# A decoder layer's opening: nested norms in closed form, one scaling moved to the last quad, projections and values in another order

## The edit

The variance of the first norm's result follows from the first variance `v` alone, so the two standard deviations are taken in one step: sqrt(v + eps) for the first norm and sqrt((1 + eps) v + eps^2) for both norms together. The opening spreads and applies only the second. The first norm's own result, needed again after attention, is scaled in the last quad, with its four spreads among that quad's steps. The order of projections, norms of chunks 2 and 3, values and maxima is new, as are the order of loads and of GpSimd's first instructions, and ScalarE takes a square root at its very start.

```diff
-        ln1 = Norm(0, nrm, None, 0, res, lambda c: c, ("out", "scaled"))
+        ln1 = Norm(0, nrm, None, 0, res, lambda c: (0, 1, 4, 4)[c], ("out", "scaled"),
+                   scratch=prob[:]...)
...
-        QK_TILES = [(c, t) for c in range(2) for t in (2, 0, 3, 1)] \
+        QK_TILES = [(c, t + m) for m in range(KT) for c in range(2) for t in (2, 0)] \
...
         def _(sp):
             for c in range(NCH):
-                if c == 1:
-                    sp.wait_ge(c_in, 16 * 4)
                 sp.dma_start(nrm[...], a["xT"][...]).then_inc(x_in[c], 16)
-            sp.dma_start(w3[:], a["wqkv"]).then_inc(w_in3, 16)
+                if c == 1:
+                    sp.dma_start(w3[:], a["wqkv"]).then_inc(w_in3, 16)
...
         def _(act):
-            for t, n in ((vec[:], "vec"), (ident[:], "ident"), (caus_f[:], "causal"), (mean_w[:], "mean_w")):
+            act.dma_start(mean_w[:], a["mean_w"]).then_inc(mean_in, 16)
+            act.dma_start(vec[:], a["vec"]).then_inc(vec_in, 16)
+            for t, n in ((ident[:], "ident"), (caus_f[:], "causal")):
...
-            def second_deviation(c):
-                act.wait_ge(v2, c + 1)
-                act.activation(sd[:, c % 2, 1, :], sd[:, c % 2, 1, :], ACT.Sqrt, bias=v_("eps")).then_inc(sd2, 1)
+            def both_deviations(c):
+                act.wait_ge(ln1.var, c + 1)
+                if c >= 2:
+                    act.wait_ge(ln1.rs, c - 1)
+                act.activation(sd[:, c % 2, 1, :], bank(ln1.bank(c), TPC), ACT.Sqrt, bias=v_("eps_twice"), scale=1 + EPS)
+                act.activation(sd[:, c % 2, 0, :], bank(ln1.bank(c), TPC), ACT.Sqrt, bias=v_("eps")).then_inc(ln1.sd, 1)
...
+            act.activation(sd[:, 0, 0, 0:1], v_("eps"), ACT.Sqrt)
             square(ln1)(0)
-            deviation(ln1)(0)
+            both_deviations(0)
             square(ln1)(1)
-            second_deviation(0)
-            deviation(ln1)(1)
-            second_deviation(1)
+            both_deviations(1)
             first_bias(0)
...
         def _(dve):
+            def invert_both(c):
+                dve.wait_ge(ln1.sd, c + 1)
+                dve.reciprocal(rs1[:, c], sd[:, c % 2]).then_inc(ln1.rs, 1)
+
             def scale_twice(c):
                 dve.wait_ge(ln1.bc, c + 1)
+                dve.wait_ge(vec_in, 16)
+                for k in range(KT):
+                    dve.scalar_tensor_tensor(nrm[:, k, cols_of(c)], res[:, k, cols_of(c)], v_("g_attn", k),
+                                             bank(ln1.bank(c)), ALU.mult, ALU.mult).then_inc(ln1.scaled, 1)
+
+            def scale_once(c):
+                dve.wait_ge(xl_bc, c + 1)
                 for k in range(KT):
                     at = res[:, k, cols_of(c)]
-                    dve.tensor_tensor(at, at, bank(ln1.bank(c)), ALU.mult).then_inc(rs2, 1)
-                dve.wait_ge(rs2, 2 * c + 2)
-                for k in range(KT):
-                    dve.scalar_tensor_tensor(nrm[:, k, cols_of(c)], res[:, k, cols_of(c)], v_("g_attn", k), bank(4),
-                                             ALU.mult, ALU.mult).then_inc(ln1.scaled, 1)
+                    dve.tensor_tensor(at, at, bank(5 + c % 3), ALU.mult).then_inc(xl_scaled, 1)
...
             for u in range(SUNITS):
                 maximum(0, u)
+                if u == 0:
+                    total_squares(ln1)(2)
                 if u == 1:
-                    invert_second(2)
-                    total_squares(ln1)(3)
-                if u == 3:
-                    scale_twice(2)
...
+                    total(ln1)(3)
+                if u == 3:
+                    invert_both(2)
+                if u == 4:
+                    scale_twice(2)
+                if u == 7:
+                    center(ln1)(3)
+                if u == 8:
+                    total_squares(ln1)(3)
+                if u == 11:
+                    invert_both(3)
+                if u == 13:
                     scale_twice(3)
...
+            for c in range(NCH):
+                scale_once(c)
...
         def _(pe):
+            def spread(columns, at):
+                for t in range(TPC):
+                    mm = pe.matmul(bank(at)[:, t * P:(t + 1) * P], columns[:, t:t + 1].to_broadcast([P, P]), ident[:],
+                                   start=True, stop=True)
+                return mm
+
+            def spread_twice(c):
+                pe.wait_ge(ln1.rs, c + 1)
+                spread(rs1[:, c, 1], ln1.bank(c)).then_inc(ln1.bc, 1)
+
+            def spread_once(c):
+                if c >= 3:
+                    pe.wait_ge(xl_scaled, 2 * (c - 3) + 2)
+                spread(rs1[:, c, 0], 5 + c % 3).then_inc(xl_bc, 1)
...
             def values_of(u):
-                pe.wait_ge(ln1.out, 2 * NCH)
+                pe.wait_ge(ln1.out, 2 * (u // 2) + 2)
...
             mean(ln1)(0)
             mean(ln1)(1)
+            pe.wait_ge(c_in, 16 * 2)
             variance(ln1)(0)
+            spread_twice(0)
             variance(ln1)(1)
-            spread_out(ln1)(0)
-            mean(ln1)(2)
-            spread_out(ln1)(1)
             qk_projection(0, 2)
+            spread_twice(1)
             qk_projection(0, 0)
-            variance(ln1)(2)
-            qk_projection(0, 3)
-            mean(ln1)(3)
-            qk_projection(0, 1)
+            mean(ln1)(2)
             qk_projection(1, 2)
             unit(0, 0)
             unit(0, 1)
             qk_projection(1, 0)
-            spread_out(ln1)(2)
-            variance(ln1)(3)
-            for u in range(2, 6):
+            variance(ln1)(2)
+            for u in range(2, SUNITS):
                 unit(0, u)
-            qk_projection(1, 3)
-            qk_projection(1, 1)
-            for u in range(6, SUNITS):
-                unit(0, u)
-                if u == 9:
-                    spread_out(ln1)(3)
-                if u % 3 == 2 and u // 3 in range(4, 12):
-                    values_of(u // 3 - 4)
+                if u == 4:
+                    spread_twice(2)
+                if u == 5:
+                    values_of(0)
+                if u == 7:
+                    mean(ln1)(3)
+                if u == 8:
+                    qk_projection(0, 3)
+                if u == 10:
+                    values_of(1)
+                    variance(ln1)(3)
+                if u == 12:
+                    qk_projection(0, 1)
+                    spread_twice(3)
+                if u in (15, 18):
+                    values_of(u // 3 - 3)
+                if u in (21, 24):
+                    qk_projection(1, (3, 1)[u // 3 - 7])
+                if u in (27, 30):
+                    values_of(u // 3 - 5)
+            values_of(6)
             for u in range(LEAD):
                 if u == 1:
                     turn(0)
+                    values_of(7)
                 unit(1, u)
...
                     if qk_tile_of(n, s):
                         qk_projection(*qk_tile_of(n, s))
+                    if n == XQUADS - 1 and s % 2 == 0 and s < 2 * NCH:
+                        spread_once(s // 2)
```

More of the change, by code:

```diff
@@ L50 @@
                   ("g2", 2), ("b2", 2), ("ffb1", FT), ("ffb2", 2), ("xbq", 2), ("xbk", 2), ("xbo", 2),
-                  ("eps", 1), ("hmask", P // HD), ("jmask", 2)]:
+                  ("eps", 1), ("eps_twice", 1), ("hmask", P // HD), ("jmask", 2)]:
     VEC[_name] = (sum(n for _, n in VEC.values()), _n)
@@ L109, in layer @@
         xrow_max = sb("xrow_max", [P, 2, 32])
+        rs1 = xrow_max[:, 0, 0:NCH * 2 * TPC].rearrange("p (c w t) -> p c w t", c=NCH, w=2)
         s_w3 = ExitStack()
@@ L230, in layer @@
         res1, res2, res4, res5 = sem("res1"), sem("res2"), sem("res4"), sem("res5")
-        ln1 = Norm(0, nrm, None, 0, res, lambda c: c, ("out", "scaled"))
+        ln1 = Norm(0, nrm, None, 0, res, lambda c: (0, 1, 4, 4)[c], ("out", "scaled"),
+                   scratch=prob[:].rearrange("p a b c n -> p (a b c n)").rearrange("p (k t) -> p k t", k=KT))
         ln2 = Norm(1, res, res1, 1, nrm, lambda c: 5 + c % 2, ("scaled",), "g1",
@@ L237, in layer @@
                    late=lambda c: (7, 3, 3, 3)[c])
-        rs2, r1sq, v2, sd2, xl_ready, b1_set = [
-            sem(n) for n in ("rs2", "r1sq", "v2", "sd2", "xl_ready", "b1_set")]
+        xl_bc, xl_scaled, b1_set, mean_in, vec_in = [
+            sem(n) for n in ("xl_bc", "xl_scaled", "b1_set", "mean_in", "vec_in")]
         qk_ps, qk_hi, qk_raw, qk_lo, v_ps, v_done, keys_one = [
@@ L474, in _ @@
             for c in range(NCH):
+                sp.dma_start(nrm[:, :, c * CH:(c + 1) * CH], a["xT"][:, :, c * CH:(c + 1) * CH]).then_inc(x_in[c], 16)
                 if c == 1:
-                    sp.wait_ge(c_in, 16 * 4)
-                sp.dma_start(nrm[:, :, c * CH:(c + 1) * CH], a["xT"][:, :, c * CH:(c + 1) * CH]).then_inc(x_in[c], 16)
-            sp.dma_start(w3[:], a["wqkv"]).then_inc(w_in3, 16)
+                    sp.dma_start(w3[:], a["wqkv"]).then_inc(w_in3, 16)
             def load_k1(n, done, at):
```

(110 more changed lines are left out.)

## The program it belongs to

```python
xl = (x - mean(x)) / sqrt(var(x) + 1e-5)                       # first norm, no gain
xn = (xl - mean(xl)) * rsqrt(var(xl) + 1e-5) * g_attn + b_attn # second norm, of the first one's result
q, k, v = split(xn @ qkv_w + qkv_b)                            # 16 heads of 16
attn = softmax(causal(q @ k.T / 4)) @ v
h = xl + attn @ out_w + out_b                                  # xl comes back here
...                                                            # norm, 8-step scan, norm, GELU block
x = x + layer(xl)
x = x + cross_attention(norm(x), ctx)                          # 77 keys
x = x + tree_ffn(norm(x))                                      # 8 trees of 255 nodes
```

## Where the time went without the edit

| what | before |
|---|---|
| median time | 923.31 us (922.53 to 925.67) |
| profiled execution: its own time, span | 923.5 us, 921.8 us |
| busy share of the span: TensorE, VectorE, ScalarE, GpSimd | 95%, 63%, 53%, 19% |
| TensorE busy in 0 to 20 us, 20 to 40 us | 8.24 us, 17.95 us |
| TensorE busy in 40 to 50, 50 to 60, 60 to 70, 70 to 80 us | 8.66, 6.44, 9.29, 10.00 us |
| granted TensorE clock in 25 to 30 and 60 to 70 us (1.00 around them) | 0.66, 0.66 |
| TensorE, VectorE and ScalarE busy in 325 to 360 us | 33.29, 10.42, 22.34 us |

### One profiled run, no edit

One profiled execution on the slowest core, in us unless ns is written; L12 is line 12 of the kernel. 1 busy time (PEld: TensorE's weight loads), 2 busy tenths in 40 slices (PEclk: granted clock), 3 DMA queues, 4 the chain that ended last, 5 costly groups with the idle time before them and its releaser, 6 DMA issues. The chain is left out here.

```text
span 921.8 us, 11158 instructions
## 1 busy us (share of the span) xinstructions
PE 875.4 (95%) x3905; PEld 534.9 (58%) x3920; DVE 580.0 (63%) x872; ACT 491.6 (53%) x711; POOL 175.9 (19%) x206
## 2 busy tenths in 40 slices
PE   4879999999999999999999999998988999999998
PEld 3556555555555434544446778764434777777775
DVE  3568766766877606668879774464454576565554
ACT  2433566666655675666657565536446533535332
POOL 9411233233223221000002540000013710000000
PEclk9989999999999999999999999997797999999999
DMA  4041251451473215200000000113455400000000
GB/s 140 13 80 34 48 94 33 86 93 33 86 128 58 50 17 181 99 1 0 1 0 16 7 1 0 35 40 80 94 118 112 134 0 24 1 7 18 0 24 24
DMA packets 21880, 46.28 MB, mean 50 GB/s; under 512 B 7897, under 2 KB 10841, under 8 KB 21441
## 3 DMA queue, kind: packets, MB, share of 16 engines
q1 hardware_dynamic: 19136, 43.17, 20.9%
q10 hardware_dynamic: 2080, 1.27, 0.6%
q0 software_dynamic: 608, 1.12, 0.5%
HBM read 17.03 MB, written 2.29 MB: 21 GB/s over the span
## 5 line engine op out<-in xcount | busy, mean ns | idle before, releaser
L1169 DVE TENSOR_REDUCE part_max<-psum 128x4 f32<-128x512 f32 x288 | 185.6, 687 | 76.4 <-PE psum L1684 57.4
L858 ACT ACTIVATE prob<-psum 128x1024 f32<-128x1024 f32 (+1 forms) x192 | 145.5, 809 | 85.6 <-PE psum L1706 85.1
L1684 PE MATMUL psum<-k,nat_hi 128*128 128x512 f32 x288 | 118.6, 453 | 6.4 <-DVE part_max L1169 5.1
L1706 PE MATMUL psum<-q,k 128*128 128x512 f32 (+3 forms) x384 | 96.8, 354 | 1.4 <-ACT prob L858 1.4
L1068 ACT ACTIVATE silu<-psum,wt_bias 128x512 f32<-128x512 f32 x64 | 40.5, 684 | 102.3 <-PE psum L348 83.7
L1684 PEld LDWEIGHTS psum<-k,nat_hi 128*128 128x128 f32 x288 | 51.6, 190 | 66.3 <-issue 52.9
L1723 PE MATMUL psum<-prob,vq 128*32 128x512 f32 (+3 forms) x768 | 81.8, 498 | 1.3 <-POOL prob L696 1.2
L696 POOL TENSOR_SCALAR_AFFINE_SELECT prob<-prob 128x256 f32<-128x256 f32 x128 | 52.3, 416 | 155.9 <-ACT prob L858 154.7
L1706 PEld LDWEIGHTS psum<-q,k 128*128 128x128 f32 x384 | 65.0, 189 | 22.4 <-ACT prob L858 11.5
L1571 DVE TENSOR_TENSOR masked_lo<-masked,masked_hi 128x1024 fp32r<-128x1024 f32 x32 | 41.3, 1291 | 42.4 <-ACT masked_hi L1075 42.4
L346 PE MATMUL psum<-masked_hi,wt_hi 128*128 128x512 f32 x128 | 56.1, 438 | 1.9 <-DVE masked_lo L1571 1.9
(11 more groups left out here) (170 smaller groups left out, 1608.1 us busy)
## 6 DMA issues: line engine op xcount, KB each, us to landing
k<-nat_hi SPq DMA_DIRECT2D x92, 64.0 KB, 2.3
xq<-xq_b SPq DMA_DIRECT2D x36, 128.0 KB
q<-nat_hi SPq DMA_DIRECT2D x32, 128.0 KB, 2.3
wt<-in_wt SPq DMA_DIRECT2D x8, 512.0 KB, 4.2
nrm<-in_xT SPq DMA_DIRECT2D x4, 512.0 KB, 5.3
k<-nat_lo SPq DMA_DIRECT2D x32, 64.0 KB, 2.3
q<-nat_lo SPq DMA_DIRECT2D x16, 128.0 KB, 2.4
nrm<-stage SPq DMA_DIRECT2D x32, 64.0 KB, 2.3
```

The lines of the kernel that those rows point to most:

```text
L858: act.activation(prob[:, s % 2, p, :, q0:CH], psum[:, 2 * p:2 * p + 2, q0:CH], ACT.Exp, scale=SCALE)\
L1169: dve.tensor_reduce(part_max[:].rearrange("q (j p i) k -> q p j i k", j=2, p=2)[:, :, :, i, kt], bank(5 + unit_slot[n, u] % 3).rearrange(" ...
L1684: mm = pe.matmul(heads, rounded(nat_hi[:, m, i * P:(i + 1) * P]), k1[:, qd, :, kt * P:(kt + 1) * P], start=True, stop=i != kt)
L1706: mm = pe.matmul(bank(2 * p + j)[:, q0:CH], k2[:, qd, p, j, kt * P:(kt + 1) * P], q2[:, qd, p, c * CH + q0:(c + 1) * CH], start=True, stop ...
```

## Forecast, written ahead of the run

TensorE was taken to bound nearly all of the kernel except its opening, where it waits for the norm chain, maxima and loads until 88.10 us. Sum: 923.3 - 13 + 3.5, given as about 913.5 us, range 908 to 919.

## Timing with the edit

New time over old: 0.9885, so faster.

The changed kernel took 909.39 us (median of 4 runs, 907.82 to 913.44) against 922.92 us before, 13.5 us less by the medians. The ratio, taken beside the runs of the kernel before, is 0.9885 with a 95% interval of 0.9855 to 0.9915: 10.6 us less, between 7.8 and 13.4, so that the medians stand at the upper edge. The profiled execution took 907.82 us, its span 906.1 us.

The account below looks back on a forecast made before the run.

Parts of the forecast that it names:

- The opening alone decides: Whole kernel: nothing behind quad 0's first scores is shortened, so the gain is their earlier start, 13 us, less the last quad's cost.
- About 10 us ahead of the first projection: Opening: cuts on chunk 0's chain and chunk 1's spread and variance move the first projection from 29.27 to about 19 us.
- Half a spread: Chunk 0's chain in the opening: the change removes half of the 3.43 us spread.
- the table load: Chunk 0's chain in the opening: the load between centring and squaring is removed from the way, 1.28 us.
- 3 us more from there to the scores: First projection to quad 0's scores: halved spreads of chunks 2 and 3 and moved values save 3 us more.
- the values' new place: Opening, before the scores: moving values among and behind the maxima lets chunk 3's norm off their path.
- The last quad pays 3.5 us: Last quad: four spreads of about 1.0 us add nearly 4 us, less small idle gaps; VectorE's scalings fit idle time.
- The way to slower: Opening: chunk 2's and 3's norms queue between maxima, TensorE stalls, its clock falls; about 926 us, slower 0.02.
- the forecast 75 us: Opening: quad 0's scores were to start at about 75 us, 13 us earlier than 88.10.

## Looking back

### Why the prediction was right

The main cause of the 13.5 us by which the median fell is work taken off the way to quad 0's scores: the closed form of the nested norm and the first norm's scaling moved to the last quad. With both put back, the nested chain in one piece and the new order and loads kept, the kernel took 918.91 us, not measurably different from before (ratio 0.9989, 0.9961 to 1.0017), and of the 14.77 us at the scores 10.22 were lost again. With the nested chain alone put back it took 915.75 us, with the scaling alone 914.44 us (in the trace, scores 6.45 and 5.99 us later), against 909.39 us. With only the old order of the instruction lists put back it took 910.75 us, with scores 0.68 us later: once that work is gone, the new place of projections and values brings about 1 us in the trace and nothing that the totals can show.

Point by point:

- *The opening alone decides, and the gain is how much earlier the scores start.* Right. The scores came 14.77 us earlier, the output projection 13.09 us; the total fell by 13.5 us by the medians, by 10.6 us by the ratio.
- *About 10 us ahead of the first projection, which would start at 19 us.* It started at 20.85 us, 8.4 us earlier than before. Three things were mis-sized. Half a spread saved 1.35 us, not 1.7: its eight matmuls took 2.08 us, all at the slower clock (the next eight took 1.05 us), while the sixteen of before, in 3.43 us, ended at the faster one (the mean right behind them took 1.02 us, earlier ones 2.05). Left out was that ScalarE's list has chunk 1's two roots ahead of chunk 0's bias, which began only at 19.38 us though the scaling of its first half was over by some 18.3 us (an estimate: 17.57 and half of the pair's 1.40); that is about 1 us. And the table load, counted at 1.28 us, made chunk 0's squares ready 1.45 us earlier, but its variance started only 0.79 us earlier (13.01 in place of 13.80 us), because TensorE was still at chunk 1's mean.
- *3 us more from there to the scores,* about 2 of them from halved spreads and the rest from the values' new place. Mis-sized: 58.83 us became 52.48 us, 6.35 less. The two half spreads saved 1.8 us, as forecast. Beside them, TensorE's waits fell from 6.5 to 1.6 us, and the slow clock behind a wait of 2.77 us (some 3 us lost) was gone; against that, the first projection ran at the slower clock (3.42 in place of 1.88 us), and a spread and a mean that had stood ahead of it came inside (2.1 us). Together that is about 6.1 us. The forecast named the idle time and the slow clock and then gave them only about 1 us, by way of the values' new place. That reason is not borne out: with the removed work still gone but the whole old order put back, values at their old place too, the scores came at 74.01 us, with waits of 1.44 us at most and no fall of the clock. The values' place alone was not tried.
- *The last quad pays 3.5 us.* Mis-sized: it pays 1.7 us. Without the spreads and scalings the time from scores to output projection was 254.30 us, with them 256.01. The forecast counted the spreads almost in full, for TensorE is what ScalarE waits for there. But TensorE waited there too, four times 0.3 us for ScalarE, and the spreads fill those 1.1 us; beside that its busy time grew by 2.8 us, not by four times 1.05, for a reason that stays open.
- *The way to slower, norms queueing between the maxima and a falling clock,* was not taken by the change, but it is real: with the nested chain put back in one piece, TensorE waited 2.78 us ahead of chunk 2's spread, the clock fell to 0.50, and the scores came 6.45 us later.

The sum as written, 923.3 - 13 + 3.5, gives 913.8 us and not 913.5. The measured 909.39 us came 4.1 us under the forecast: two terms were too cautious (by 3.35 us between projection and scores, by 1.8 us in the last quad), one too hopeful (by 1.85 us ahead of the projection); together 3.3 us. The rest is within the scatter of the totals. So the way the gain is made was foreseen, and that the scores came so near the forecast 75 us is in part luck, two errors of opposite sign.

Open: how the 4.55 us that order, loads and early root gain at the scores without the removal divide among the three; none of them was tried alone in that state. The trace shows chunk 0's squares ready at 11.58 us in place of 13.03, mostly by the early table load. The loads did not bring chunk 0 earlier: its first sum starts at 6.38 us before and between 5.76 and 6.82 us with the new loads.

### What to carry to other kernels

In this kernel work taken off a serial chain ahead of a saturated loop came through to the end of the stage, 13.1 us of 14.8; work moved behind it, to a place where two engines wait for each other by turns, cost less than its own length, 1.7 us for four spreads of 1.05. Price a removed step together with the wait behind it and the clock behind the wait: steps that lengthened TensorE's waits ahead of two spreads from 0.74 to 1.69 us and from 1.03 to 2.78 us cost 6.4 us in all. Before an instruction list is rearranged, see whether the wait that it is to fill still exists once the work is cut.

### What the runs showed of the hardware

- The granted clock in the profile's rows reads 1.00 from the start of the span, yet TensorE's first work ran at half speed: in the changed kernel the first projection took 3.42 us and the next one, the same four instructions, 1.88 us, and in 22 to 24 us, in the midst of the slow one, the column shows 1.00:

```profile
22.00:24.00 2.00, 2.00 (x4) 0.83 (x3) 0.00 (x0) 0.00 (x0) 2.00 (x1) 1.00 0.00 0
```

  The duration of a known instruction tells more there than the column.
- Executions of one kernel differed by up to 9.5 us (914.33 to 923.80 us for the kernel before, in one series of 16), as much as most of the effects here. The fastest of these shows a mean granted clock of 0.985, the slowest 0.974. From the output projection to the end, where nothing was changed, the profiled spans took 579.4 us before, 576.8 us after and 574.7 us with the scaling put back in a free bank, and in the 40 us from 280 us behind that projection's start the granted clock was 0.76, 0.83 and 1.00. What sets that was not looked into.
- Positions in the opening scatter less than the totals, but they do scatter: chunk 0's first sum started between 5.76 and 6.82 us in the kernels with the new loads. Counted from it, the first projection came 14.57 us later both in the changed kernel and in the one without the first norm's scaling, which are equal up to there.
- The length of a wait alone did not tell whether TensorE's clock would fall. Behind 2.05 us of waiting ahead of chunk 1's spread in the kernel before, the granted clock was 0.50 in 26 to 28 us; behind 2.13 us ahead of chunk 2's spread, with the nested chain and the scaling put back, it stayed at 1.00.
